# Projections of chunks 2 and 3 between the attention steps of the first stage, and the gated product on GpSimd

## The chip, the cores and the metric

The kernel runs on the 8 cores of one Trainium2 chip, each core on one element of the batch, with no exchange between them. The metric is the device time in microseconds of the slowest core. The trace is of core 1, the slowest of the profiled execution.

## What is computed

Per core: x is 2048 tokens of 1024 channels in float32. One transformer layer, pre-norm:

```
xn = layernorm(x)
q1, k1 = xn Wq1', xn Wk1'   (16 heads x 4)      q2, k2 = xn Wq2', xn Wk2'   (16 heads x 8)
v  = xn Wv'                 (16 heads x 64)
logits = (q1 k1')(q2 k2') * 32**-0.5, causal;   attn = softmax(logits) v
x  = x + attn Wo' + bo
xn2 = layernorm(x)
x  = x + (silu(xn2 Wg'/127) * (xn2 Wu'/127)) (Wd'/127)'     hidden size 3072, integer weights
```

The product of the two small inner products is one inner product of length 32 of expanded queries and keys: Q is (q1 expanded) times (q2 expanded), and K likewise.

## The kernel before

**Layout.** Channels lie on the partitions, tokens along the free axis, and the tokens are cut into four chunks of 512. A 33rd row of Q and K carries the negated row maximum, so the scores leave TensorE already shifted.

**The set-up** (L575 to 675 on TensorE, L829 to 880 on ScalarE, L939 to 1003 on VectorE, L505 to 524 on GpSimd) goes through all four chunks one after the other. For a chunk: the input is cast to bf16 (`cast`, GpSimd; VectorE for chunk 0) and squared (`squares`, ScalarE), TensorE sums both with a matrix of 1/1024 (`stats1`, 16 matmuls), `variance`, `rstd_first`, `centre` (GpSimd) and `normalise` (VectorE, 8 slices) give xn; `project` does 3 x 8 matmuls, ScalarE copies the three results (L859), and `expand` runs 16 times: two matmuls 512 wide, a ScalarE copy into exsc (L865, L868), a VectorE multiplication into Q or K (L994, L996). Between them `values` computes v (L629) for chunks 0, 1 and half of chunk 2. In the loop of chunk c the layer norm of chunk c + 1 is prepared. Chunk 3's loop also has the row maxima of the first two head pairs.

**The attention steps.** Chunk c has 8 head pairs of NK[c] = 4(c + 1) steps, 320 steps in all: 32, 64, 96, 128. A step on TensorE (L860 to 880) is: `scores` of one key tile into S_PS (it waits for the last exponential), `maxima` of a head pair two ahead into A_PS (it waits for the last reduction), `weigh` of the step before, a share of the *fill*, and a second maxima round where one is due. For the last two head pairs of chunks 0 to 2 some or all steps have two rounds. ScalarE does the exponential (L888), VectorE reduces the maxima (`reduce_round`, L963), SP's queue moves maxima and sums between rows and columns.

**The fill** is written out ahead of time (`base_section`, `section`, L135 to 184). Each chunk's section is a list of groups (kind, chunk, index, matmuls, units); TensorE takes share(c, n + 1) - share(c, n) units in step n, which is even over the steps, and a matmul is a unit. Section 0 holds the 12 value groups left over. Section c + 1 holds chunk c's output projection (`wo`), its second layer norm (`mean`, `sq`, `rstd`, `apply`), its 24 pairs `gate` and `up` of 8 matmuls each, and `down` of 24 matmuls; `rest` is empty units, `rb` broadcasts the reciprocal sums of a head pair over rows. The last section runs behind the last step.

Groups use two PSUM banks in turn (F_PS, `BANK_NO`): a group waits until the group two before it has been read (`f_free`). `done_in` says in which step ScalarE and VectorE handle a group: where its last unit falls, and for VectorE's gate and up 3 units later. In a step VectorE does the first reduction, an inversion of sums if due (L1011, L1015), then the groups, then further reductions.

**Gate and up.** ScalarE takes tanh of gate (L920); VectorE computes actg = (th + 1) gate (L1050) and h = 63.5 actg up (L1055), both reading PSUM. The second layer norm is `centre2` on GpSimd (L531, two buffers cen) and `apply` on VectorE (L1047).

**Weights** stream through a ring of 10 tiles of 256 KB on GpSimd's queue (L562, L564), in the order of use; a load waits until TensorE has used the tile ten before (`tile_mm`). Some tiles are stored as bf16 in DRAM (L544) and read back from there.

```
            e.wait_ge(ex_mul, 64)
            e.wait_ge(v_ev, N_VFIRST)
```

These waits (L797) keep the first scores behind all four chunks' projections.

## Time and profile before

| | us |
|---|---|
| median of 3 runs | 1248.26 (1246.52 to 1249.26) |
| the profiled execution | 1247.05 |
| its span on core 1 (cores: 1229.9 to 1245.5) | 1245.5 |
| TensorE busy in it | 1098.8 (88%) |
| VectorE, ScalarE, GpSimd busy | 700.6, 494.9, 306.7 |
| chain of work that ended last | TensorE 72%, VectorE 12%, issue 7%, ScalarE 4%, DMA 4% |

The span is the time from the first to the last instruction of the core. A busy TensorE is not one at its peak: the ends of matmuls are modelled, and the granted clock (PEclk, 1.00 for 2.4 GHz and 0.50 for 1.2 GHz) has to be read beside it. An instruction's row gives what ended the idle time before it.

### The profile page before, as it was taken

The numbers are of one execution on the slowest core, as the hardware profiler recorded it, in microseconds if no ns is written. First come the engines' busy times: TensorE is split into PE (matmuls) and PEld (weight loads), VectorE is DVE, ScalarE is ACT, GpSimd is POOL, SyncE is SP. The second block draws the span as 40 slices with busy tenths as digits, with TensorE's granted clock in tenths as the row PEclk, the third lists the DMA queues.
The fourth block names the chain that finished last, engine by engine and source line by source line (L and its number), as shares of the span: only waits on it lengthen the run. The fifth ranks groups of instructions, "written<-read, shape, count | busy, mean of one in ns | idle before, by whom it ended". The sixth has DMA issues, their size and how long they took to land.

```text
span 1245.5 us, 19864 instructions; the slowest of 8 cores (1229.9 to 1245.5 us)
## 1 busy us (share of the span) xinstructions
PE 1098.8 (88%) x6240; PEld 436.9 (35%) x6240; DVE 700.6 (56%) x917; ACT 494.9 (40%) x636; POOL 306.7 (25%) x471
## 2 busy tenths in 40 slices
PE   2888788798999888988999888987999999889998
PEld 0333234333333333333333333332333333334443
DVE  3455757677555655666666656766777621443321
ACT  3466455244333323534443433644455545211100
POOL 1434400014222222242232221213111111242221
PEclk8899879687999999998999999999999999989999
DMA  9420512052788787739677864504222253434444
GB/s 216 112 68 1 86 39 40 19 74 49 120 130 129 113 130 165 130 70 183 131 146 145 195 136 113 104 9 131 76 87 75 79 146 110 128 127 144 145 149 130
DMA packets 70915, 136.48 MB, mean 110 GB/s; under 512 B 23264, under 2 KB 23392, under 8 KB 70560
## 3 DMA queue, kind: packets, MB, share of 16 engines
q0 software_dynamic: 41232, 107.77, 41.2%
q1 hardware_dynamic: 29584, 27.45, 8.3%
q8 instruction: 56, 0.92, 0.3%
q14 instruction: 43, 0.35, 0.1%
HBM read 142.32 MB, written 29.36 MB: 138 GB/s over the span
## 4 chain that ended last, share of the span: by engine, by line
PE 72%; DVE 12%; issue 7%; ACT 4%; DMA 4%; POOL 1%; DVEq 0%; SPq 0%; ACTq 0%; POOLq 0%
PE ps L775 25%; PE ps L788 12%; PE ps L712 10%; PE ps L693 6%; PE ps L645 5%; DVE mpart L963 5%; PE ps L753 4%; PE ps L596 2%; PE ps L729 2%; PE ps L629 1%; DMA xf<-xT 1%; DVE xn L954 1%; PE ps L659 1%; DMA dcol<-un 1%; DVE h L1055 1%
## 5 line engine op out<-in xcount | busy, mean ns | idle before, releaser
L963 DVE TENSOR_REDUCE mpart<-ps 128x2 f32<-128x1024 f32 (+2 forms) x320 | 340.6, 1064 | 220.2 <-PE ps L645 140.3
L888 ACT ACTIVATE Pt<-ps 128x1024 bf16<-128x1024 f32 (+1 forms) x320 | 286.5, 895 | 401.9 <-PE ps L693 231.7
L775 PE MATMUL ps<-xn,ring 128*128 128x512 bf16 x1536 | 374.2, 383 | 30.4 <-DVE actg L1050 13.8
L775 PEld LDWEIGHTS ps<-xn,ring 128*128 128x128 bf16 x1536 | 146.6, 98 | 222.1 <-issue 66.5
L788 PE MATMUL ps<-h,ring 128*128 128x512 bf16 x768 | 185.9, 389 | 5.5 <-DVE h L1055 3.9
L562 POOL DMA_DIRECT2D ring<-wscr x187 | 100.4, 538 | 350.2 <-PE ps L775 222.7
L712 PE MATMUL ps<-Pt,VO 128*128 128x512 bf16 (+3 forms) x640 | 179.7, 364 | 0.0
L645 PE MATMUL ps<-K,Q 33*128 33x512 bf16 (+3 forms) x640 | 119.0, 365 | 45.2 <-DVE mpart L963 44.5
L693 PE MATMUL ps<-Q,K 33*128 33x512 bf16 (+3 forms) x640 | 118.3, 366 | 9.0 <-ACT Pt L888 6.7
L1050 DVE SCALAR_TENSOR_TENSOR actg<-th,ps 128x512 f32<-128x512 f32 x96 | 65.7, 685 | 86.1 <-ACT th L920 86.1
L788 PEld LDWEIGHTS ps<-h,ring 128*128 128x128 bf16 x768 | 75.2, 100 | 98.0 <-issue 17.6
L920 ACT ACTIVATE th<-ps 128x512 f32<-128x512 f32 x96 | 57.3, 597 | 125.2 <-PE ps L775 124.8
L1055 DVE SCALAR_TENSOR_TENSOR h<-actg,ps 128x512 bf16<-128x512 f32 x96 | 65.7, 684 | 26.5 <-PE ps L775 25.4
L693 PEld LDWEIGHTS ps<-Q,K 33*128 33x128 bf16 x640 | 31.6, 93 | 137.1 <-issue 137.1
L564 POOL DMA_DIRECT2D ring<-wgT x40 | 21.3, 533 | 187.6 <-PE ps L753 117.5
L712 PEld LDWEIGHTS ps<-Pt,VO 128*128 128x128 bf16 x640 | 39.8, 99 | 77.7 <-issue 66.3
L1059 DVE TENSOR_TENSOR resid<-resid,ps 128x512 f32<-128x512 f32 x32 | 21.9, 685 | 78.6 <-PE ps L788 78.4
L753 PE MATMUL ps<-attn,ring 128*128 128x512 bf16 x256 | 62.8, 390 | 0.6 <-DVE resid L1035 0.3
L531 POOL TENSOR_TENSOR cen<-resid,mean 128x512 f32<-128x512 f32 x32 | 42.2, 1332 | 76.4 <-DVE xn L1047 65.1
L645 PEld LDWEIGHTS ps<-K,Q 33*128 33x128 bf16 x640 | 34.1, 95 | 74.7 <-issue 74.5
L659 PE MATMUL ps<-maskrhs_sb,masklhs_sb 64*128 64x64 bf16 x1024 | 59.9, 196 | 0.0
L659 PEld LDWEIGHTS ps<-maskrhs_sb,masklhs_sb 64*128 64x128 bf16 x1024 | 49.1, 100 | 19.1 <-issue 3.5
(76 smaller groups left out, 845.9 us busy)
## 6 DMA issues: line engine op xcount, KB each, us to landing
ring<-wscr POOLq DMA_DIRECT2D x187, 256.0 KB, 3.5
wscr<-ring POOLq DMA_DIRECT2D x80, 256.0 KB, 6.1
ring<-wgT POOLq DMA_DIRECT2D x40, 256.0 KB, 5.6
ring<-wuT POOLq DMA_DIRECT2D x40, 256.0 KB, 5.6
ring<-wdT POOLq DMA_DIRECT2D x40, 256.0 KB, 5.4
xf<-xT SPq DMA_DIRECT2D x8, 1024.0 KB, 10.3
resid<-xT SPq DMA_DIRECT2D x32, 256.0 KB, 7.7
out<-resid SPq DMA_DIRECT2D x32, 256.0 KB, 4.3
```

The lines of the kernel that those rows point to most:

```text
L562: e.dma_start(out=ring[slot], in_=wscr[k // 2][:, k % 2, :]).then_inc(ld_ring[slot], 16)
L645: mm = e.matmul(to[:, hh * 512:hh * 512 + wd], Q33[c][p][p0:p0 + 33, qt * 128:(qt + 1) * 128], K33[p][p0:p0 + 33, rd * 512:rd * 512 + wd], ...
L659: mm = e.matmul(to[:, c0:c0 + 64], masklhs_sb[r, m0:m0 + 128], maskrhs_sb[r, kind * 64:kind * 64 + 64], start=False, stop=(half == 1))
L693: mm = e.matmul(S_PS[:, hh * 512 + off:(hh + 1) * 512], K33[p][p0:p0 + 33, i * 128:(i + 1) * 128], Q33[c][p][p0:p0 + 33, off:512], start=T ...
L712: mm = e.matmul(PV[:, hh * 512 + off:(hh + 1) * 512], VO[:, v0:v0 + 128], Pt[n % 2][:, hh * 512 + off:(hh + 1) * 512], start=(i == 0), sto ...
L753: mm = e.matmul(fb, ring[t % RING][:, k * 128:(k + 1) * 128], attn[k], start=(k == 0), stop=(k == 7))
L775: mm = e.matmul(fb, ring[t % RING][:, k * 128:(k + 1) * 128], xn2[k], start=(k == 0), stop=(k == 7))
L788: mm = e.matmul(fb, ring[t % RING][:, k * 128:(k + 1) * 128], h[8 * j + k], start=(j == 0 and k == 0), stop=(j == 2 and k == 7))
L888: e.activation(Pt[n % 2].rearrange("p (a t) -> p a t", a=2)[:, :, off:512], S_PS.rearrange("p (a t) -> p a t", a=2)[:, :, off:512], AF.Exp ...
L963: e.reduce_max(mpart[G % 2].rearrange("p (a x) -> p a x", a=2)[:, :, qt * 4 + rd:qt * 4 + rd + 1], frm.rearrange("p (a t) -> p a t", a=2)[ ...
L1050: e.scalar_tensor_tensor(act_g[m % 2], th[m % 2], 1.0, fb, ALU.add, ALU.mult).then_inc(f_sem(key), 1)
L1055: e.scalar_tensor_tensor(h[m], act_g[m % 2], 63.5, fb, ALU.mult, ALU.mult).then_inc(f_sem(key), 1)
```

## The change

1. The set-up covers chunks 0 and 1 with their values (NFIRST = 2), then chunk 3's statistics and chunk 2's projection. The first scores wait for that. The maxima of the first two head pairs move into chunk 1's loop. `project` goes by k outside and by weight inside. xb has a buffer for each chunk.
2. Section 0 is written by hand (`slots_of_section0`): 64 expansions of half width (two matmuls 256 wide each) for chunks 2 and 3, eight value groups of chunk 2 and the three projections of chunk 3 in steps 14 to 16. Chunk 3's normalisation is in steps 5 to 12. VectorE handles an expansion one unit late, so the last one of a step in the step behind.
3. Section 1 has the eight value groups of chunk 3 in place of 48 empty units. The residual loads of chunk 0 come together at its start.
4. ScalarE copies up times 63.5 into cen, GpSimd multiplies it with actg into h, from its queue behind the ring load that follows tile `up`. `down` waits for h by thirds.
5. The applies of chunks 1 to 3 on VectorE are placed at rstd + 8 + 8m units.

```diff
@@ planner @@
+NFIRST = 2
+V_LATER = [(c, u) for c in range(NFIRST, NCH) for u in range(8)]
...
+def slots_of_section0():
+    slots = [[] for _ in range(NS[0])]
+    val = [("val", 2, u, 8, 8) for u in range(8)]
+    ex = {c: [("ex", c, m, 2, 1) for m in range(32)] for c in (2, 3)}
+    for n in range(NS[0]):
+        if n >= 8 and n % 4 == 0:
+            slots[n].append(("rb", 0, n // 4 - 2, 4, 1))
+        if n in PJ_SLOTS:
+            slots[n].append(("pj", 3, n - PJ_SLOTS[0], 8, 8))
+            continue
+        e = ex[2] if n < PJ_SLOTS[0] else ex[3]
+        count = 3 if n in EX3_SLOTS else 2
+        slots[n].append(e.pop(0))
+        if n in VAL_SLOTS:
+            slots[n].append(val.pop(0))
+        slots[n] += [e.pop(0) for _ in range(count - 1)]
+    return slots
+
+RSTD_SLOT = 3
+APP_SLOT = 5
+PJ_SLOTS = (14, 15, 16)
+EX3_SLOTS = (3, 7, 11, 13, 23, 27)
+VAL_SLOTS = (2, 5, 8, 10, 18, 21, 24, 28)
...
-        s += [("rest", c, k, 0, 4) for k in range(12)]
+        s += [("val", 3, u, 8, 8) for u in range(8)]
...
-        end = at + (late if alone else 0)
+        end = at + (late if alone else min(late, 1) if kind == "ex" else 0)
+        if kind == "rstd":
+            rstd_at = at
+        elif kind == "apply" and cc > 0:
+            end = rstd_at + 8 + 8 * m
@@ SP @@
+            e.dma_start(out=ident_sb, in_=din["ident"]).then_inc(ld_ident, 16)
             load_x(2)
             load_x(3)
...
-                    if c == 0:
-                        e.wait_ge(ex_mul, 64)
-                        load_resid(0, p)
+                    if c == 1 and p == 0:
+                        wait_bank_read(e, ("ex", 3, 30))
+                        wait_bank_read(e, ("ex", 3, 31))
+                        for m in range(8):
+                            load_resid(0, m)
@@ GpSimd @@
+            def gated(c, m):
+                wait_bank_read(e, ("gate", c, m))
+                wait_bank_read(e, ("up", c, m))
+                e.tensor_mul(h[m], act_g[m % 2], cen[m % 2]).then_inc(h_mul, 1)
...
+                    for m in range(24):
+                        if t == TILE_NO["up", c, m, 0] + RING:
+                            gated(c, m)
@@ TensorE @@
-            for c in range(NCH):
+            for c in range(NFIRST):
                 project(c)
-                if c + 1 < NCH:
-                    stats1(c + 1)
+                stats1(c + 1)
...
+                    if c == 1 and 4 <= j < 12:
+                        if j == 4:
+                            e.wait_ge(ld_mask, 48)
+                            e.wait_ge(p_var, 3)
+                        maxima((j - 4) // 4, j % 4, na, S_PS)
                         na += 1
+            stats1(3)
+            project(2)
...
+                        elif kind == "ex":
+                            j, t0 = m // 2, m % 2 * 256
...
+                            e.matmul(fb[:, 0:256], (Eq1_sb if j % 2 == 0 else Ek1_sb)[:, cs],
+                                     q1k1[:, t0:t0 + 256], start=True, stop=True)
+                            e.matmul(fb[:, 256:512], E2_sb[:, cs], (q2 if j % 2 == 0 else k2)[:, t0:t0 + 256],
+                                     start=True, stop=True).then_inc(exh_mm, 1)
+                            yield
...
-                            if m == 0:
-                                wait_bank_read(e, ("gate", c, 23))
-                                wait_bank_read(e, ("up", c, 23))
                             for j in range(3):
+                                if m == 0:
+                                    e.wait_ge(h_mul, 24 * c + 8 * (j + 1))
...
-            e.wait_ge(ex_mul, 64)
-            e.wait_ge(v_ev, N_VFIRST)
+            e.wait_ge(ex_mul, 16 * NFIRST)
+            e.wait_ge(v_ev, 8 * NFIRST)
@@ ScalarE @@
+                elif kind == "ex":
...
+                    if m // 2 % 2 == 0:
+                        e.activation(exq[k % 4], f_bank(key)[:, 0:256], AF.Copy).then_inc(exh_copy, 1)
...
+                elif kind == "up":
+                    wait_tile(e, "up", c, m)
+                    if m >= 2:
+                        e.wait_ge(h_mul, 24 * c + m - 1)
+                    e.activation(cen[m % 2], f_bank(key), AF.Copy, scale=63.5).then_inc(f_sem(key), 1)
@@ VectorE @@
+                if kind == "ex":
+                    k, j, t0 = 32 * (c - 2) + m, m // 2, m % 2 * 256
+                    e.wait_ge(exh_copy, k + 1)
+                    if j % 2 == 0:
+                        e.tensor_mul(Q33[c][j // 2][:, t0:t0 + 256], exq[k % 4], fb[:, 256:512]
+                                     ).then_inc(f_sem(key), 1)
...
                 elif kind == "gate":
                     e.wait_ge(g_tanh, 24 * c + m + 1)
+                    if m >= 2:
+                        e.wait_ge(h_mul, 24 * c + m - 1)
...
-                elif kind == "up":
-                    wait_tile(e, "up", c, m)
-                    wait_bank_read(e, ("gate", c, m))
-                    e.scalar_tensor_tensor(h[m], act_g[m % 2], 63.5, fb,
-                                           ALU.mult, ALU.mult).then_inc(f_sem(key), 1)
...
+                        if APP_SLOT <= n < APP_SLOT + 8:
+                            normalise(3, n - APP_SLOT)
```

## Rows read from the trace of the kernel before

**Rows 1.** Windows of core 1: us, busy per engine (instructions), PEclk, DMA share, GB/s.

```profile
0.00:168.80 168.80, 119.29 (x496) 43.74 (x496) 89.93 (x123) 82.08 (x121) 56.40 (x51) 0.90 0.42 93
168.80:214.70 45.90, 43.12 (x422) 20.93 (x422) 27.51 (x45) 25.30 (x37) 0.00 (x0) 0.94 0.21 38
214.70:246.30 31.60, 24.32 (x161) 9.73 (x162) 20.43 (x28) 9.61 (x14) 0.00 (x0) 0.68 0.12 23
246.30:260.80 14.50, 12.70 (x74) 4.70 (x71) 9.85 (x14) 6.98 (x8) 0.00 (x0) 0.64 0.03 4
260.80:479.00 218.20, 194.61 (x1193) 78.90 (x1191) 134.46 (x181) 78.57 (x104) 59.83 (x100) 0.96 0.72 112
479.00:1245.50 766.50, 704.77 (x3904) 278.92 (x3902) 418.45 (x529) 292.35 (x354) 190.48 (x320) 0.98 0.50 122
```

**Rows 2.** Timeline of PE in the set-up: start us, us, engine line op, [idle before].

```profile
36.52 6.34 PE L596 MATMUL ps<-xn,wqk 128*128 128x512 bf16 x17 [0.81 <-DVE xn L954]
...
100.86 0.38 PE L612 MATMUL ps<-qk,Ek_sb 128*128 128x512 bf16 x1 [0.90 <-DVE K L996]
...
106.99 5.34 PE L596 MATMUL ps<-xn,wqk 128*128 128x512 bf16 x24 [1.16 <-DVE K L996]
...
168.83 0.61 PE L693 MATMUL ps<-Q,K 33*128 33x512 bf16 x2 [1.99 <-DVE K L996]
```

**Rows 3.** Timeline of DVE in the set-up.

```profile
98.28 1.77 DVE L954 TENSOR_TENSOR xn<-xf,rstd 128x512 bf16<-128x512 f32 x1
99.97 0.74 DVE L996 SCALAR_TENSOR_TENSOR K<-ps,cells_sb,exsc 128x512 bf16<-128x512 f32 x1
...
104.13 0.68 DVE L954 TENSOR_TENSOR xn<-xf,rstd 128x512 bf16<-128x512 f32 x1
...
146.31 0.42 DVE L963 TENSOR_REDUCE mpart<-ps 128x2 f32<-128x256 f32 x1
```

**Rows 4.** Timeline of PE over one attention step of chunk 0.

```profile
182.85 0.23 PE L693 MATMUL ps<-Q,K 33*128 33x128 bf16 x2
...
183.05 0.39 PE L645 MATMUL ps<-K,Q 33*128 33x512 bf16 x2
...
184.41 0.39 PE L693 MATMUL ps<-Q,K 33*128 33x512 bf16 x2
```

**Rows 5.** Timeline of DVE in the steps of chunk 0.

```profile
183.61 1.23 DVE L963 TENSOR_REDUCE mpart<-ps 128x2 f32<-128x1024 f32 x1 [0.71 <-PE ps L659]
...
207.95 0.43 DVE L1015 CAST dexp<-dinv 128x512 bf16<-128x512 f32 x1 [0.17 <-DVE dinv L1011]
...
210.07 0.68 DVE L1030 TENSOR_TENSOR attn<-un,ps 64x512 bf16<-64x512 f32 x1
```

**Rows 6.** The page, its parts 5 and 6.

```profile
L788 PE MATMUL ps<-h,ring 128*128 128x512 bf16 x768 | 185.9, 389 | 5.5 <-DVE h L1055 3.9
L562 POOL DMA_DIRECT2D ring<-wscr x187 | 100.4, 538 | 350.2 <-PE ps L775 222.7
...
L920 ACT ACTIVATE th<-ps 128x512 f32<-128x512 f32 x96 | 57.3, 597 | 125.2 <-PE ps L775 124.8
L1055 DVE SCALAR_TENSOR_TENSOR h<-actg,ps 128x512 bf16<-128x512 f32 x96 | 65.7, 684 | 26.5 <-PE ps L775 25.4
...
L531 POOL TENSOR_TENSOR cen<-resid,mean 128x512 f32<-128x512 f32 x32 | 42.2, 1332 | 76.4 <-DVE xn L1047 65.1
...
resid<-xT SPq DMA_DIRECT2D x32, 256.0 KB, 7.7
```

**Rows 7.** Waits of PE: us in total, times, longest us.

```profile
PE ps L775 <- DVE actg L1050: 13.8, 17, 2.6
...
PE ps L775 <- DVE h L1055: 10.1, 15, 1.4
```

**Rows 8.** Timeline of PE behind a burst of three applies.

```profile
846.37 0.39 PE L645 MATMUL ps<-K,Q 33*128 33x512 bf16 x2 [4.12 <-DVE mpart L963]
```

**Rows 9.** Windows of core 1, columns as in rows 1.

```profile
216.00:224.00 8.00, 5.13 (x45) 2.32 (x43) 5.50 (x7) 3.31 (x5) 0.00 (x0) 1.00 0.21 38
```

More of the change, by code:

```diff
@@ L107 @@
 CARRY = (4, 5, 6, 7)
-V_FIRST = {0: range(8), 1: range(8), 2: range(4), 3: range(0)}
-V_LATER = [(2, u) for u in range(4, 8)] + [(3, u) for u in range(8)]
-N_VFIRST = 20
+NFIRST = 2
+V_LATER = [(c, u) for c in range(NFIRST, NCH) for u in range(8)]
 def a_rounds(G):
@@ L165, in section @@
 def section(n):
+    if n == 0:
+        return [g for slot in SECTION0 for g in slot]
     base = base_section(n)
@@ L214, in share @@
 def share(c, n):
+    if c == 0:
+        return sum(u for slot in SECTION0[:n] for (_, _, _, _, u) in slot)
     total = sum(u for (_, _, _, _, u) in SECTIONS[c])
@@ L577, in stats1 @@
                     e.wait_ge(p_var, c)
+                if c == 3:
+                    e.wait_ge(a_red, 8)
                 for half in range(2):
-                    e.wait_ge(p_cast, 2 * c + half + 1)
+                    if c == 0:
+                        e.wait_ge(p_cast0, half + 1)
+                    else:
+                        e.wait_ge(p_cast, 2 * c + half - 1)
                     for k in range(4 * half, 4 * half + 4):
-                        e.matmul(bank(0), avg_sb, xb[:, k * 512:(k + 1) * 512], start=(k == 0), stop=(k == 7))
+                        e.matmul(bank(0), avg_sb, xb[c][:, k * 512:(k + 1) * 512], start=(k == 0), stop=(k == 7))
                     e.wait_ge(p_sq, 2 * c + half + 1)
@@ L589, in project @@
                     e.wait_ge(ex_mul, 16 * c)
-                for n in range(3):
-                    if c == 0:
-                        e.wait_ge(ld_wqk[n], 16)
-                    for k in range(8):
-                        if n == 0:
-                            e.wait_ge(p_app, 8 * c + k + 1)
+                for k in range(8):
+                    e.wait_ge(p_app, 8 * c + k + 1)
+                    for n in range(3):
+                        if c == 0 and k == 0:
+                            e.wait_ge(ld_wqk[n], 16)
                         mm = e.matmul(bank(4 + n), wqk_sb[n][:, k * 128:(k + 1) * 128],
                                       xn[c % 2][:, k * 512:(k + 1) * 512], start=(k == 0), stop=(k == 7))
-                    mm.then_inc(pj_mm, 1)
+                        if k == 7:
+                            mm.then_inc(pj_mm, 1)
             def expand(c, j):
@@ L615, in values @@
             def values(c, j):
-                per = len(V_FIRST[c])
-                if per == 0:
-                    return
-                steps = 16 // per
-                u, part = j // steps, j % steps
+                u, part = j // 2, j % 2
                 half, t = u // 4, u % 4
@@ L627, in values @@
                         e.wait_ge(v_ev, n - 1)
-                for k in range(8 // steps * part, 8 // steps * (part + 1)):
+                for k in range(4 * part, 4 * part + 4):
                     mm = e.matmul(bank(2 + u % 2), xn[c % 2][:, k * 512 + t * 128:k * 512 + (t + 1) * 128],
@@ L631, in values @@
                                   start=(k == 0), stop=(k == 7))
-                if part == steps - 1:
+                if part == 1:
                     mm.then_inc(v_mm, 1)
@@ L855, in _, with projected @@
             squares(1, 1)
-            for c in range(NCH):
+            def projected(c):
                 for i, dst in enumerate((q1k1, q2, k2)):
@@ L859, in _ @@
                     e.activation(dst, bank(4 + i), AF.Copy).then_inc(pj_ev, 1)
+            for c in range(NFIRST):
+                projected(c)
                 for j in range(16):
@@ L868, in _ @@
                         e.activation(exsc[1], b, AF.Identity, bias=cells[:, C_KROW:C_KROW + 1]).then_inc(ex_copy, 1)
-                    per = len(V_FIRST[c])
-                    if per and j % (16 // per) == 16 // per - 1:
-                        u = j // (16 // per)
+                    if j % 2 == 1:
+                        u = j // 2
                         half, t = u // 4, u % 4
@@ L985, in _ @@
             na = 0
-            for c in range(NCH):
+            for c in range(NFIRST):
                 for j in range(16):
@@ L1020, in section_vec @@
                 kind, c, m = key
-                if kind in ("rest", "rstd", "val"):
+                if kind in ("rest", "rstd", "up", "val", "pj"):
                     return
```

129 lines of the change are left out of this document (81 added, 48 removed).

## The prediction

> **What bounds the kernel now.** First the busy times by stretch [rows 1]. Up to 168.8 us lies the set-up: layer norm, projections and expansions of the four chunks, TensorE busy for 119 us. Then come the 320 attention steps: steps 0 to 23 in 45.9 us (1.91 each, TensorE busy 43.1), 24 to 31 in 31.6, the light start of chunk 1 in 14.5, and from there on TensorE is busy for nine tenths. So the set-up and the steps around 214 to 261 us hold the idle time, and a change pays where it empties those without slowing what is dense.
>
> Next the set-up on TensorE's timeline [rows 2]: chunk 2's projection starts at 106.99 and the first scores at 168.83, so chunks 2 and 3 take 61.8 us there. VectorE is the partner in it [rows 3].
>
> Then one attention step on TensorE [rows 4]: scores at 182.85, maxima at 183.05, behind them weighing and three value matmuls, the next scores at 184.41. VectorE starts its reduction of the maxima at 183.61, 0.76 us after the scores started [rows 4, 5], and nothing on TensorE wants that reduction before the next step's maxima. This is what the change alters.
>
> **Set-up, part by part.** The sum is made against the profiled execution's own 1247.05 us, which is 1.2 under the median 1248.26.
>
> Chunk 1's loop ends at 106.99 - 1.16 = 105.8 on TensorE [rows 2]. Projection by k instead of by weight: now 17 matmuls remain after chunk 0's last normalised slice, 6.3 us [rows 2]; then 3 remain. The next statistics wait for chunk 1's late input, so I take 2.5 of the 6 (ends 0 and 5). Chunk 1's loop takes in eight maxima rounds: the reductions of 0.42 to 1.23 us (256 to 1024 wide [rows 3, 5]) are 6.6 us on a VectorE that there already does an expansion (0.74) and a slowed normalisation, so +6 (ends 4 and 8). Behind it come 16 statistics and 24 projection matmuls at 5.34/24 = 0.216 [rows 2], 8.7 us. First scores: 105.8 - 2.5 + 6 + 8.7 = 118. **Set-up: -50** (ends -47 and -53). On the queues: SP loads the identity (32 KB) ahead of chunk 2's input and issues the eight residual loads together at the start of chunk 1 instead of one per head pair; they are wanted only after eight value groups, so they cost nothing, and without that cover one landing, 7.7 us [rows 6]. GpSimd casts without waiting for the statistics, and its ten first ring loads come in step 12 instead of the set-up, over 100 us before the first use.
>
> **Steps 0 to 23.** They lose 72 value matmuls (-15.6 us) and get 47 half-width expansions of two matmuls (+10.3 at half of 0.216 each), six value groups (+10.4) and 24 projection matmuls (+5.2): TensorE alone would need 56 us, not 46. VectorE's 27.5 us [rows 1] gets 47 multiplications and eight normalisations of 0.68 [rows 3]; a 256-wide multiplication lies between 0.34 (half of 0.68) and 0.68, and the 256-wide reduction of 0.42 [rows 3] is nearest. That makes 53 us. Neither is the bound I expect, which is a loop between them. There are two banks, each is released by VectorE's multiplication, and the last expansion of a step is multiplied only behind the next step's reduction. The other expansion of that step wants this bank. So a step lasts: scores and maxima until the reduction starts 0.76, reduction 0.83 (mean of four widths), multiplication 0.41, handover 0.14 to 0.15 (a product ends at 100.71, the expansion behind it starts at 100.86 [rows 2, 3]), the second expansion 0.22, in all **2.4 us**, where TensorE's own work is 1.65 (1.91 less three value matmuls, plus four half-width ones). A value group wants the same bank, so such a step is 2.15 (the 2.4 without its last expansion) + 1.73 + 0.22 = 4.1; a third expansion adds 0.4; a projection step is 3.0. Sum: 10 x 2.4 + 5 x 2.8 + 6 x 4.1 + 3 x 3.0 = 72. In front of the awaited multiplication come eight normalisations (5) and four inversions of 0.75, dexp with its reciprocal [rows 5] (3); the bank of three row-broadcasts needs two products of 0.68 [rows 5] (4); ScalarE's two rstd operations, taken at 0.6 each like its tanh, cost 1, and the weighing that follows the fill in every second step of four 0.4 x 6 (2). **87 us, +41** (ends: 56, TensorE alone, and 115, below).
>
> **Steps 24 to 31.** Two reductions each, with the second round of maxima behind the last expansion: each gets 0.6 to 0.7, two of them also a value group behind a broadcast. **+8.5** (ends +1 and +16).
>
> **Chunk 1's fill.** Values of chunk 3 replace 48 empty units by 64 matmuls of 0.216 = 13.8 us. The stretch 246.3 to 260.8 runs with TensorE's clock at 0.64 [rows 1] and light steps, part of which is now filled and not added. **+8** (ends 0 and 14).
>
> **Gate and up.** VectorE loses 96 products of 0.684; ScalarE gets 96 copies near the 0.6 us of its tanh, on an engine that is busy for 36 to 38% there [rows 1, 6]; GpSimd gets 96 products near its subtraction of 1.33 [rows 6]. TensorE now waits 10.1 us for h in the gates, 3.9 in the down part and 13.8 for actg [rows 6, 7]. The bank of up is now free after a ScalarE copy in its own step, not a VectorE product three units late, and the down part waits for h by thirds: I take 12 of the 28 (ends 0 and 20). GpSimd's queue: behind the last step a pair of tiles lasts 16 x 0.216 = 3.5 us on TensorE and needs two load issues of 0.54 [rows 6] and one product, 2.4; with a store issue 3.0. The ring of ten tiles covers a load that is issued 1 us late. Without that cover it is the third rival. **-12.**
>
> Does GpSimd slow VectorE? Beside GpSimd's cast the normalisation, with two operands in SBUF, takes 1.77 us instead of 0.68, while the multiplication with one operand in PSUM that follows takes 0.74 as ever [rows 3]. The reductions and actg read PSUM, so I cost this at nothing. The Trainium skill, "SBUF — State Buffer", section "Who interferes with whom", has an exclusive lock that takes a VectorE instruction with two SBUF inputs or in a two-port mode, and not one with a single SBUF input. By it only the small dexp casts would be caught here.
>
> **The applies of chunks 1 to 3** are spread, one each 8 units from rstd on. Today they come in threes, and one such burst keeps TensorE waiting for 4.12 us [rows 8]. There are six in attention. **-7** (ends -2 and -12).
>
> **Sum:** -50 + 41 + 8.5 + 8 - 12 - 7 = -11.5, so 1235.6, and 1.2 more against the median: **1237 us**.
>
> **Rivals.** (1) *The first stage hides its work.* If ScalarE's and VectorE's orders let the multiplications slip into idle time, steps 0 to 23 take 66 instead of 87, about a sixth over TensorE's 56. For it: both engines have that much room. Against: the order on VectorE is fixed, and a bank cannot be reused before. It gives -32.5, **1216**.
>
> (2) *TensorE's clock falls in the first stage; slower than before.* From 216 to 224 us it was busy 5.13 of 8 us at 2.4 GHz, the granted clock then fell, and over steps 24 to 31 its mean is 0.68 [rows 1, 9], which mixes 2.4 and 1.2 GHz. My plain step is busy for about the same share. At 1.2 GHz fifteen steps get longer by 0.6, six value steps by 2.3 and three projection steps by 1.7 (their matmuls doubled): +28, steps 0 to 23 take 115 us, and the kernel **1265**. It decides from a stage of 138 us: the set-up gives 50, the two later parts 19, chunk 1 takes 8, which leaves 61 over today's 77.5. I expect 127. Against it: value groups and projections are dense, and today's steps 0 to 23 had a clock of 0.94 [rows 1]. The Trainium skill, "TensorE: Matmul & The Clock Gate", section "A second HAM failure mode: psum-queue depth-cycling", says that a TensorE pausing often between groups while cycling through PSUM banks can swing between both clocks; it speaks against this change, and by it the sum would be this rival's.
>
> (3) *GpSimd becomes late.* If its product sits behind load issues so that ring loads are late by 0.5 us for each of 24 pairs behind the last step, 12 us come on top and the 12 gained are gone: **1261**.
>
> (4) *It doesn't do what it says:* first scores at 130 rather than 118, because chunk 3's statistics wait for its squares and casts: **1249**.
>
> **From cases to numbers.** About 0.2% is what a measurement of this kernel can tell from no change, so 1245.8 to 1250.8 is the same. Forecast 0.45, own range 1224 to 1249; rival 1: 0.22; rival 2: 0.18; rival 3: 0.08; rival 4: 0.07. Faster: 0.38 + 0.22 + 0.01 + 0.05 (from the milder ends of rivals 3 and 4) = 0.66. Slower: 0.02 + 0.17 + 0.05 = 0.24. Same: the other 0.10. The range reaches from somewhat below rival 1 to rival 2, **1210 to 1265**.
>
> **What would show it.** First scores at 115 to 122 us. Steps 0 to 23 in 80 to 95 us, with the expansion line waiting for the K and Q multiplications: under 70 is rival 1, over 105 with the clock near 0.5 rival 2. Chunk 1's steps some 8 us longer. h gone from TensorE's waits, and no ring wait above today's in the tail, else rival 3. No 4 us wait of the maxima near the applies. A stage 0 of under 80 us, or one over 138, would make the prediction wrong.

## The result, and the profile after

The changed kernel takes 1258.3 us (median of four runs), the kernel before 1247.4 beside it: ratio 1.009, 95% interval 1.007 to 1.011. It is **slower by 0.9%**, where the prediction had 1237 and called faster the likeliest. The time lies inside the range, the sign is wrong. In some executions the cores of a die ran at a lower clock throughout and took longer (1338.9 us in one of after, over 1370 in two of e1's four), and every ratio here leaves those out.

The profiled execution of after took 1257.9 us, span 1256.1, on core 6. Its windows, cut at the first scores, at steps 24 and 32 and at the starts of chunk 2 and the tail (us, busy per engine, clock, DMA share, GB/s):

```profile
0.00:117.65 117.65, 83.39 (x376) 32.60 (x378) 59.27 (x83) 55.23 (x78) 41.06 (x34) 0.96 0.41 106
117.65:218.52 100.87, 72.28 (x517) 31.72 (x517) 51.48 (x101) 46.14 (x89) 12.78 (x18) 0.73 0.21 35
218.52:266.69 48.17, 32.89 (x189) 12.82 (x188) 25.99 (x42) 16.19 (x31) 0.00 (x0) 0.54 0.01 2
266.69:512.56 245.87, 219.63 (x1330) 90.61 (x1327) 130.26 (x171) 104.49 (x144) 91.79 (x124) 0.94 0.65 109
512.56:1072.54 559.98, 528.39 (x3150) 205.11 (x3148) 324.94 (x392) 293.41 (x364) 198.55 (x277) 0.98 0.51 122
1072.54:1256.10 183.56, 170.11 (x756) 72.43 (x753) 45.57 (x66) 39.88 (x63) 86.68 (x115) 0.98 0.44 138
```

Against [rows 1]: the set-up went from 168.8 to 117.65, as forecast. Steps 0 to 23 went from 45.9 to 100.9, steps 24 to 31 from 31.6 to 48.2, and no engine is busy for more than 72% of either. TensorE's clock fell from 0.94 to 0.73 and from 0.68 to 0.54. So the stage holds both waits and a slow clock. What TensorE waits for in it (us in total, times, longest):

```profile
PE ps L802 <- DVE K L1139: 15.6, 11, 3.1
PE ps L802 <- DVE Q L1136: 13.1, 15, 1.6
PE ps L700 <- DVE mpart L1069: 5.3, 7, 1.0
PE ps L810 <- DVE K L1139: 2.8, 3, 1.0
```

L802 is the expansion, L810 the values, L1136 and L1139 the multiplications that release their bank. One plain step (step 1) on the three engines, in order of time (L771 weighs, L995 and L997 are ScalarE's copies):

```profile
120.02 0.34 PE L750 MATMUL ps<-Q,K 33*128 33x384 bf16 x2 [0.32 <-ACT Pt L973]
120.25 0.42 DVE L1136 TENSOR_TENSOR Q<-exsc,ps 128x256 bf16<-128x256 bf16 x1 [1.43 <-ACT exsc L995]
...
120.70 0.69 DVE L1069 TENSOR_REDUCE mpart<-ps 128x2 f32<-128x512 f32 x1
120.82 0.27 PE L802 MATMUL ps<-qk,Ek_sb 128*128 128x256 bf16 x1 [0.23 <-DVE Q L1136]
...
121.31 0.41 DVE L1136 TENSOR_TENSOR Q<-exsc,ps 128x256 bf16<-128x256 bf16 x1
...
121.86 0.27 PE L802 MATMUL ps<-qk,Ek_sb 128*128 128x256 bf16 x1 [0.66 <-DVE Q L1136]
...
122.24 0.59 PE L771 MATMUL ps<-Pt,VO 128*128 128x512 bf16 x2
...
122.76 0.28 PE L750 MATMUL ps<-Q,K 33*128 33x256 bf16 x2
```

The expansion at 121.86 waits for the second multiplication of Q, which belongs to the step before and stands behind this step's reduction on VectorE. That is the loop of the prediction, and at its price: 2.4 us, and 0.4 for a weighing that stands behind the fill, as in this step, against 2.74. The eight matmuls of a value group at either clock:

```profile
124.94 1.89 PE L810 MATMUL ps<-wv,xn 128*128 128x512 bf16 x8 [0.96 <-DVE K L1139]
...
136.40 3.57 PE L810 MATMUL ps<-wv,xn 128*128 128x512 bf16 x8 [1.05 <-DVE K L1139]
```

Six of the eight value groups of the stage take 3.57 us on this core, two take 1.89.

What the clock alone costs can be read by setting cores beside each other, for they run the same instructions in the same execution, and their clocks fall at different steps. Steps 2 and 10, first on core 1, then on core 7:

```profile
121.09:127.54 6.45, 6.03 (x27) 2.28 (x28) 1.77 (x3) 1.30 (x4) 1.05 (x1) 0.51 0.01 4
160.90:165.65 4.75, 3.26 (x28) 1.59 (x28) 2.28 (x4) 1.29 (x4) 0.00 (x0) 1.00 0.00 0
```

```profile
121.14:125.35 4.21, 3.25 (x27) 1.59 (x27) 1.77 (x3) 1.08 (x4) 1.06 (x1) 1.00 0.01 2
157.93:164.57 6.64, 5.68 (x27) 2.12 (x26) 2.28 (x4) 1.49 (x4) 0.00 (x0) 0.54 0.00 0
```

VectorE's work is equal to the hundredth (1.77 and 2.28 us). The core whose clock is low in a step is 2.24 us longer in step 2 and 1.89 in step 10, and in step 10 it is the other core than in step 2.

The third part, on the page:

```profile
L1169 DVE SCALAR_TENSOR_TENSOR actg<-th,ps 128x512 f32<-128x512 f32 x96 | 65.8, 686 | 132.6 <-ACT th L1024 132.0
L579 POOL TENSOR_TENSOR h<-actg,cen 128x512 bf16<-128x512 f32 x96 | 122.8, 1279 | 4.3 <-ACT cen L1021 2.0
L1021 ACT ACTIVATE cen<-ps 128x512 f32<-128x512 f32 x96 | 57.5, 599 | 84.1 <-PE ps L856 83.9
```

ScalarE's copy costs 0.599 us and GpSimd's product 1.28, as taken (0.6, and 1.33 from [rows 6]). VectorE's actg, 685 ns before, takes 686 beside it, so the reading of [rows 3], that an operand in PSUM is spared, held. The tail has not grown, so the rival of a late GpSimd is out.

### The profile page after: what moved, and what is told of

It reads as the page before. It is cut to its first block, busy times and chain, and to the rows that moved or that the text cites. A ratio compares the mean times of both kernels' runs of the same rounds, so it can differ in the third digit from the quotient of the medians.

```text
span 1256.1 us, 20551 instructions; the slowest of 8 cores (1242.8 to 1256.1 us)
## 1 busy us (share of the span) xinstructions
PE 1106.7 (88%) x6304; PEld 445.3 (35%) x6304; DVE 637.5 (51%) x853; ACT 555.3 (44%) x764; POOL 430.9 (34%) x567
## 4 chain that ended last, share of the span: by engine, by line
PE 74%; DVE 9%; issue 6%; DMA 4%; ACT 4%; SPq 1%; POOL 1%; DVEq 0%; ACTq 0%; POOLq 0%
PE ps L856 26%; PE ps L868 11%; PE ps L771 11%; PE ps L750 6%; PE ps L700 5%; PE ps L834 4%; DVE mpart L1069 4%; PE ps L810 3%; DMA xf<-xT 3%; PE ps L714 1%; PE ps L845 1%; DMA dcol<-un 1%; PE ps L684 1%; ACT Pt L973 1%; DVE actg L1169 1%
## 5 line engine op out<-in xcount | busy, mean ns | idle before, releaser
L610 POOL DMA_DIRECT2D ring<-wscr x187 | 103.1, 552 | 270.3 <-PE ps L856 138.2
L868 PE MATMUL ps<-h,ring 128*128 128x512 bf16 x768 | 182.3, 383 | 1.9 <-DVE resid L1173 1.6
L771 PE MATMUL ps<-Pt,VO 128*128 128x512 bf16 (+3 forms) x640 | 180.8, 366 | 0.0
L579 POOL TENSOR_TENSOR h<-actg,cen 128x512 bf16<-128x512 f32 x96 | 122.8, 1279 | 4.3 <-ACT cen L1021 2.0
L1021 ACT ACTIVATE cen<-ps 128x512 f32<-128x512 f32 x96 | 57.5, 599 | 84.1 <-PE ps L856 83.9
L771 PEld LDWEIGHTS ps<-Pt,VO 128*128 128x128 bf16 x640 | 39.9, 99 | 75.8 <-issue 64.6
```

What stands on the lines that cost most here:

```text
L579: e.tensor_mul(h[m], act_g[m % 2], cen[m % 2]).then_inc(h_mul, 1)
L610: e.dma_start(out=ring[slot], in_=wscr[k // 2][:, k % 2, :]).then_inc(ld_ring[slot], 16)
L771: mm = e.matmul(PV[:, hh * 512 + off:(hh + 1) * 512], VO[:, v0:v0 + 128], Pt[n % 2][:, hh * 512 + off:(hh + 1) * 512], start=(i == 0), sto ...
L868: mm = e.matmul(fb, ring[t % RING][:, k * 128:(k + 1) * 128], h[8 * j + k], start=(j == 0 and k == 0), stop=(j == 2 and k == 7))
```

## The experiments

All segments below are from one profiled execution each, cut by one mark: the first scores, then the start of ScalarE's copy of the weighed values at steps 24, 32, 96 and 192, and at the end of the steps. That mark lies 1 to 3 us behind the scores of the step, so the stage reads 79.9 before and 152.2 after, instead of 77.5 and 149.0. "Clock" is the mean over the stage. Ratios are to the kernel before, with 95% intervals. A and B are before and after.

The table has the slowest core. Over all eight cores, with the same marks, the stage spreads within one execution: 77.9 to 79.9 in A, 150.4 to 153.2 in B, 131.5 to 134.3 in e1, 133.0 to 136.2 in e8, 135.0 to 140.4 in e10, 118.5 to 124.1 in e15. A difference of 2 or 3 us between two single cores shows nothing.

```
                       ratio                   set-up stage clock chunk1 chunk2 chunk3 tail
A before                                       168.8   79.9  .83  230.4  282.5  298.1  185.8
B after                1.009 (1.007 to 1.011)  117.7  152.2  .67  242.7  270.3  289.6  183.6
e3 stage alone         1.027 (1.025 to 1.029)  115.2  153.4  .67  245.4  280.4  302.7  182.2
e4 gates alone         0.991 (0.989 to 0.992)  171.6   78.7  .87  222.8  277.6  299.8  183.5
e5 applies alone       0.987 (0.985 to 0.989)  169.5   79.8  .83  230.6  272.6  289.7  185.2
e6 gates and applies   0.977 (0.975 to 0.979)  170.1   79.8  .83  222.9  269.1  287.9  184.6
e7 values in chunk 1   1.015 (1.013 to 1.017)  169.0   83.5  .66  246.5  279.4  298.4  185.8
e1 own step            0.992 (0.989 to 0.995)  115.1  134.2  .72  241.7  270.3  291.6  183.1
e2 dense               1.004 (1.002 to 1.005)  115.3  148.5  .75  242.9  268.6  290.2  185.7
e8 own step, dense     0.995 (0.994 to 0.997)  117.6  136.2  .75  241.9  270.3  289.1  181.1
e9 multiply first      0.994 (0.992 to 0.996)  117.5  136.3  .70  241.8  270.3  289.3  181.2
e10 gaps filled        0.996 (0.995 to 0.998)  116.6  140.4  .78  241.6  270.7  288.6  182.0
e11 more filled        1.004 (1.003 to 1.005)  116.5  144.9  .81  241.8  271.7  288.2  184.1
e12 before, filled     0.999 (0.998 to 1.000)  168.0   82.8  .89  227.9  280.3  299.7  184.6
e13 no multiply        0.976 (0.973 to 0.978)  116.6  111.8  .82  243.2  270.4  289.1  184.0
e14 ScalarE frees bank 0.990 (0.988 to 0.993)  115.7  130.1  .73  243.1  270.3  291.9  184.6
e15 multiply later     0.985 (0.983 to 0.987)  117.2  120.6  .77  242.4  270.6  292.0  184.8
e16 much later         0.983 (0.982 to 0.985)  116.9  125.9  .73  242.7  270.3  288.9  181.0
```

### Which part gives what

**e3: B without the gate/up part and the spread applies.**

```diff
-        elif kind == "apply" and cc > 0:
-            end = rstd_at + 8 + 8 * m
+            e.scalar_tensor_tensor(h[m], act_g[m % 2], 63.5, fb, ALU.mult, ALU.mult)
```

> The changed kernel without its gate/up part (h on VectorE as before, down waits for all of h) and without the spread applies. By the prediction's terms of -12 and -7: 1277 us, all of the difference behind the stage of chunk 0. If the gates or the applies gave nothing: 1258 to 1265.

Ratio 1.027. The two parts left out are worth 0.0183 of the time, 23 us, in B; the moved projections alone cost the kernel 34.

**e4: A with the gate/up part.**

```diff
-                    e.scalar_tensor_tensor(h[m], act_g[m % 2], 63.5, fb, ALU.mult, ALU.mult)
+                    e.activation(cen[m % 2], f_bank(key), AF.Copy, scale=63.5)
+                e.tensor_mul(h[m], act_g[m % 2], cen[m % 2])    (GpSimd)
```

> The kernel before with only the gate/up part: ScalarE copies up, GpSimd multiplies, down waits for h by thirds. By the prediction's term: -12 us, 1235; TensorE's waits for h (14 us) gone and those for actg (14 us) no longer. If an earlier wait only takes the place of the one removed: -3 to 0, 1244 to 1247, with more wait for actg. If GpSimd is late for the ring: slower than 1247, with waits of TensorE for ring loads.

Ratio 0.991, 11 us, near the forecast -12. Chunk 1 gets 7.6 us shorter, and chunk 2 4.9 on these two cores, or 2.3 by the medians of eight (279.9 and 277.6).

**e5: A with the spread applies.**

```diff
+        elif kind == "apply" and cc > 0:
+            end = rstd_at + 8 + 8 * m
```

> The kernel before with only the third part of the change: the applies of chunks 1 to 3 are put at 8 + 8m units after rstd. The prediction gave this term -7 us (ends -2 and -12). The difference of after and the kernel with the first stage alone (24.4 us) less that of the gate/up part alone (13 to 14 us) leaves -11, most of it in the segments of chunks 2 and 3. Theory of the prediction (one residue of the 4.12 us wait for each of three chunks): 1241, ratio 0.995. Theory of the difference: 1236, ratio 0.991. A rival, that the parts only help each other (the applies are worth something only where the gate chain is short): 1246 or more, ratio 0.999.

-16 us: the prediction's -7, and its end of -12, were too small. TensorE's wait for the maxima in steps 96 to 319, first in A and then in e5:

```profile
PE ps L645 <- DVE mpart L963: 23.0, 18, 4.1
```

```profile
PE ps L649 <- DVE mpart L967: 10.8, 15, 1.5
```

12 us of waits are gone, and the longest is 1.5 where it was 4.1 [rows 8]. Where the other 4 of the 16 us lie is not shown.

**e6: A with both, nothing moved.** Edit: e4's and e5's together.

> The kernel before with the gate/up part and the spread applies, and no projection moved. Alone the two gave -11 and -16 us (ratios 0.9908 and 0.9872); both together in the changed kernel, against the kernel with the first stage alone, 24. If they add up: 1218 to 1222, ratio 0.977 to 0.980, faster than before, than the changed kernel and than the multiply in its own step (0.992), and the moved stage then costs 35 us of the changed kernel's time. If they share their gain (the same wait of chunks 2 and 3), 1226 to 1230.

The gains add up. 1218.5 us is the fastest of all kernels here that compute the whole result, 29 under A and 40 under B.

**e7: A with only chunk 3's values moved from the first stage into chunk 1.**

```diff
-        return [("val", c, u, 8, 8) for (c, u) in V_LATER]
+        return [g for u in range(4, 8) for g in
+                [("val", 2, u, 8, 8)] + [("rest", 0, 100 + k, 0, 1) for k in range(16)]]
-        s += [("rest", c, k, 0, 4) for k in range(12)]
+        s += [("val", 3, u, 8, 8) for u in range(8)]
```

> The kernel before with only the values of chunk 3 moved from the first stage into the fill of chunk 1 (in the place of twelve empty entries), four groups of values left in the first stage at their old pace with empty entries between them. It measures the chunk-1 term by itself: the segment from step 32 to step 96, 230.4 us before. The prediction's term was +8 (0 to +14), after and the kernel with the first stage alone measured +12 and +15. If the fill alone does it, the segment becomes 242 to 246 and the first stage gets shorter by 8 x 8 matmuls of 0.22 us at most (-14) if TensorE binds there, and by less, or longer, if the clock falls further for the want of work; the whole 1240 to 1256. If the +12 to +15 came from the clock that the long first stage leaves behind or from something else of the move, the segment stays within 4 us of 230.

Chunk 1 takes 16 us more for 64 matmuls, 0.25 each: the empty entries had hidden nothing. And the stage they left got longer, though TensorE has 64 value matmuls less in it: by 3.6 on these two cores, by 2.0 by the medians of eight (81.9 and 79.9), with every core of e7 (81.3 to 83.5) above every core of A. Its two parts, steps 0 to 23 and 24 to 31:

```profile
169.00:219.50 50.50, 40.94 (x379) 19.66 (x386) 28.89 (x49) 24.38 (x33) 0.00 (x0) 0.74 0.15 37
219.50:252.50 33.00, 21.12 (x141) 8.97 (x142) 20.80 (x27) 8.30 (x12) 0.00 (x0) 0.55 0.07 19
```

The clock went from 0.94 and 0.68 [rows 1] to 0.74 and 0.55. The missing matmuls are worth 64 x 0.216 = 13.8 us, but TensorE's busy time fell by only 6.6 (from 68.67 to 62.06), since those that are left ran longer, and its waits for the maxima grew by 7.7 (from 8.2 to 15.9). No instruction was added; the stage got longer with the lower clock. Why the clock fell earlier is not shown by itself: before it fell TensorE had less work and longer waits.

### What holds the first stage

**e1: B with every expansion multiplied in its own step.**

```diff
-        end = at + (late if alone else min(late, 1) if kind == "ex" else 0)
+        end = at + (late if alone else 0)
```

> VectorE multiplies every expansion in its own step instead of the last one behind the next reduction. Theory (a loop over the deferred multiplication, which opens gaps on TensorE, in which the clock then falls): plain steps go from 2.4 to about 1.9 us, the stage of chunk 0 from 149 us to 100 to 118, TensorE's mean clock in it from about 0.7 to over 0.85, the kernel to 1210 to 1227 us. Rival A (the two-stage hand over TensorE, ScalarE, VectorE is too slow whatever the order): the stage stays above 135 us and the kernel within 10 us of 1258. Rival B (VectorE now stands at an expansion that is not there yet and makes the maxima late): maxima wait for reductions and the stage gets longer than 149.

The stage falls by 18 us to 134, the whole to 0.992 of A. Step 1 in it, from its scores to the next:

```profile
117.46 0.34 PE L750 MATMUL ps<-Q,K 33*128 33x384 bf16 x2 [0.32 <-ACT Pt L973]
...
118.27 0.27 PE L802 MATMUL ps<-qk,Ek_sb 128*128 128x256 bf16 x1 [0.23 <-DVE Q L1136]
...
118.60 0.27 PE L802 MATMUL ps<-qk,Ek_sb 128*128 128x256 bf16 x1
...
119.92 0.40 PE L750 MATMUL ps<-Q,K 33*128 33x256 bf16 x2
```

The second expansion comes 0.33 us behind the first, not 1.04, and the step is 2.46, not 2.74 (2.03 on the three cores whose clock stayed at 1.00 in it). But the stage missed the 100 to 118 expected. VectorE now stands 39 us for ScalarE's copies, where it stood 10 in B:

```profile
DVE Q L1136 <- ACT exsc L995: 25.4, 15, 4.3
DVE K L1139 <- ACT exsc L997: 13.6, 12, 4.1
```

**e2: B with the expansions of steps that hold nothing else issued three times**, the same for **e8** on e1:

```diff
+                            for _ in range(2 if (c, m) in TRIPLE else 0):
+                                e.matmul(fb[:, 0:256], ...)
+                                e.matmul(fb[:, 256:512], ...)
```

> In the expansion-only steps of chunk 0 the first expansion is written three times (four more half-width matmuls, 0.44 us at 2.4 GHz, in the gap before the second expansion's bank is free); the result is the same. Clock theory (the stage is 23 us over the forecast because TensorE runs at 1.2 GHz in the gaps): mean clock of steps 0 to 23 from about 0.7 to over 0.85, the stage from 149 to 130 to 140 us, the kernel 1240 to 1250. Rival (the 23 us are waits that have nothing to do with the clock): the added matmuls are hidden or are added, stage 149 to 157 us, kernel 1258 to 1266, whatever the clock does.

> After with every expansion multiplied in its own step, and the expansions of the steps that hold nothing else issued three times over (four more half-width matmuls each, same result), so TensorE has more to do and every other engine the same. Clock theory: the stage of chunk 0, 134 us with the multiply in its own step at a clock of 0.79 and 0.58, falls by about the 4 us that tripling brought in after, to 127 to 131, with the clock at 0.85 and over; the whole 1226 to 1234. Rival, that with the multiply in its own step TensorE's work is on the path: the stage grows by up to 0.43 us for each such step, to 138 to 142, the whole 1241 to 1245.

On B, more work made the stage 3.7 us shorter (4.2 by the medians of eight cores), as the clock theory has it, by less than it said. On e1 neither theory came true: 2.0 longer on the slowest core and 1.1 by the medians (133.6 and 134.7), with the clock up from 0.72 to 0.75. The spreads of the two overlap, so that is no change that can be told, for some 7 us of added matmuls.

**e10 and e11: e1 with matmuls of zero weights where TensorE waits** (e11: four more at i = 2):

```diff
+                        for q in range(8 if c == 0 and i == 3 else 0):
+                            e.matmul(PV[:, q % 2 * 512:q % 2 * 512 + 512], zero, masklhs_sb,
+                                     start=False, stop=False)
```

> After with every expansion multiplied in its own step, and in the step i = 3 of each head of chunk 0 eight matmuls of 512 columns with weights of zero, that add zero to the bank of the weighed values, issued ahead of the fill where TensorE stands up to 3 us for VectorE's multiply; 64 matmuls of 0.21 us at the full clock, and no other engine gets any work. It parts the clock from the loop: the waits on VectorE stay as they are. Clock theory (the shortfall of the stage is TensorE at 1.2 GHz after these gaps): the clock of the stage rises from 0.79 and 0.58 to 0.9 or over and the stage falls from 134 to 108 to 122, although work is added; the whole 1210 to 1226. Loop theory (the waits on VectorE are the shortfall and the clock only fills them): the stage stays within 3 us of 134 or grows by up to 14, the whole 1235 to 1250.

> The same with four further such matmuls in the step i = 2. Clock theory: as the run beside it, or a few us better where the clock there still falls (stage 105 to 122). Loop theory: 3 to 7 us worse than the run beside it.

The two parts of the stage in e1 and in e10:

```profile
115.10:205.00 89.90, 68.73 (x532) 32.59 (x532) 52.14 (x104) 46.80 (x91) 12.61 (x18) 0.79 0.22 39
205.00:249.30 44.30, 29.98 (x182) 13.53 (x181) 26.71 (x44) 15.63 (x30) 0.00 (x0) 0.58 0.01 2
```

```profile
116.60:207.20 90.60, 74.01 (x581) 35.78 (x580) 51.87 (x104) 46.48 (x92) 12.69 (x18) 0.85 0.25 39
207.20:257.00 49.80, 34.55 (x197) 15.24 (x196) 26.97 (x44) 15.42 (x31) 0.00 (x0) 0.65 0.01 2
```

The clock rose, the stage got 6 us longer, and 11 with still more work (5 and 12 by the medians). On e1 extra work doesn't pay: about 14 us of matmuls (64 at 0.21) cost 5 to 6, so over half of them fell into gaps or were paid by the clock, but not all.

**e12: A with such matmuls in its steps 20 to 31** (four each at i = 2 and 3).

> The kernel before with four matmuls of 512 columns and zero weights in the steps i = 2 and 3 of the last three heads of chunk 0 (steps 20 to 31), where its clock falls to 0.68 and TensorE waits for the reduce of the maxima. Steps 24 to 31 take 31.6 us before; at 2.4 GHz the same steps would take some 26. Clock theory: they take 26 to 29 with the clock at 0.9 or over and the kernel is 2 to 6 us faster, 1240 to 1243. Rival: the added matmuls stand in the loop from reduce to maxima, and the steps take 33 to 36, the whole 1248 to 1252.

Steps 24 to 31 took 34.5 on the slowest core instead of 32.5, with the clock at 0.80 instead of 0.68, the rival's value; the ratio, 0.999, can't be told from no change. But the cores differ. Core 2, the slowest, and then cores 1 and 7, on which the clock held at 1.00:

```profile
216.40:250.87 34.47, 25.20 (x170) 10.82 (x173) 20.24 (x27) 9.47 (x15) 0.00 (x0) 0.80 0.07 18
```

```profile
218.24:248.05 29.81, 19.68 (x173) 9.38 (x173) 20.14 (x27) 9.49 (x15) 0.00 (x0) 1.00 0.08 20
```

```profile
219.03:248.83 29.80, 19.68 (x173) 9.37 (x173) 20.13 (x27) 9.47 (x14) 0.00 (x0) 1.00 0.08 21
```

With the same instructions, the clock alone is worth 4.7 us in these eight steps. Where the filling holds it, they take 2.7 us less than on the slowest core of A, though work was added; on most cores it doesn't hold. (A's core 2, whose clock fell later, has 29.9 us at 0.83.)


**e9: e1 with the multiplication ahead of the inversion and the normalisation on VectorE** (chunk 0).

```diff
                         for key in done_in(c, n - SLOT0[c], late=3):
                             section_vec(key)
+                        if c == 0 and n in INVERT:
+                            invert_sums(INVERT[n])
```

> After with every expansion multiplied in its own step, and in the steps of chunk 0 VectorE multiplies the expansions ahead of the inversion of the sums and of the normalisation of chunk 3 instead of behind them. In the trace with the multiply in its own step TensorE stands 2.8 to 3.1 us for the multiply of the first expansion at about every fourth step, where the step of three expansions is also the one with the maxima's last reduction, the inversion (0.20 and 0.47 wait and 0.43) and a normalisation (0.68). If this order of VectorE is the loop, each of about six such gaps loses 1.5 to 2 us and the stage of chunk 0 falls from 134 to 120 to 126, the clock rises with it, the whole is 1222 to 1230. If the gaps come from the chain through ScalarE, or go on to the next wait, the stage stays at 131 to 135 and the whole at 1234 to 1239.

The stage stayed (136). The long waits went from 3.1 to 2.1 us, and TensorE then stood for maxima, broadcasts and their rows: the order only moved the wait.

**e13: e1 without the multiply.** Left out is the second factor of Q and K of chunks 2 and 3; ScalarE writes the first into place.

```diff
-                        e.activation(exq[k % 4], f_bank(key)[:, 0:256], AF.Copy)   (then VectorE)
+                        e.activation(Q33[c][j // 2][:, t0:t0 + 256], f_bank(key)[:, 0:256], AF.Copy)
+                            .then_inc(f_sem(key), 1)
```

> After with every expansion in its own step, and the multiply by the second factor left out: ScalarE writes the first factor of chunks 2 and 3 straight into Q and K and that frees the bank; TensorE's instructions are the same. If the round trip over VectorE is what still holds the stage, it falls from 134 to 105 to 118, with the clock at 0.9 or over because the gaps go. If TensorE's own work at a low clock is the path, it stays at 128 to 135. The whole 1210 to 1222 in the first case, 1231 to 1240 in the second.

At the same work on TensorE the stage falls from 134 to 112, and the clock rises from 0.72 to 0.82 by itself. So it is the way over VectorE that holds the stage: its order, its work (54.7 us busy in the stage instead of 78.9), or both. This run doesn't part them.

**e14: e1, but ScalarE copies both factors and frees the bank.** Same result as B.

```diff
-                        e.activation(exq[k % 4], f_bank(key)[:, 0:256], AF.Copy).then_inc(exh_copy, 1)
+                        e.activation(exw[k % 4], f_bank(key), AF.Copy).then_inc(f_sem(key), 1)
-                        e.tensor_mul(Q33[...], exq[k % 4], fb[:, 256:512]).then_inc(f_sem(key), 1)
+                    e.tensor_mul(dst, exw[k % 4][:, 0:256], exw[k % 4][:, 256:512])
```

> The same result as after: ScalarE copies both factors of an expansion (512 columns, 0.60 us by the copies of the values instead of 0.38) into one of four buffers and frees the bank, and VectorE multiplies from there, so TensorE's next fill no longer waits for VectorE. Loop theory: stage 112 to 125, the whole 1216 to 1230, faster than with the multiply in its own step (134, 1236). Rival, that the reduce of the maxima or the clock holds the stage and the bank only follows: 130 to 137, the whole 1232 to 1240.

130, the rival's value, though VectorE also has 7 us less to do (71.6 instead of 78.9), as its multiplications now read bf16 operands from SBUF. VectorE still stands for the copies, in front of the next reduction:

```profile
DVE Q L1139 <- ACT exw L997: 26.0, 17, 4.7
DVE K L1139 <- ACT exw L999: 15.6, 19, 4.8
```

**e15: e14 with eight buffers and each multiplication up to a step later**; **e16** up to two.

```diff
-        end = at + (late if alone else 0)
+        end = at + (late if alone or kind == "ex" else 0)      (e16: 2 * late)
```

> As with ScalarE copying both factors and freeing the bank, but with eight buffers and each multiply up to one step later, behind the next maxima, so that VectorE no longer stands for the copy in front of the multiply (in the trace with four buffers it stands 42 us for 64 of these copies, with the multiply in its own step 39). Theory after the runs so far: the loop has two halves, VectorE in order behind ScalarE's copy and TensorE in order behind VectorE's release; only with both gone does the stage fall, from 134 (own step) and 130 (bank freed by ScalarE) towards the 112 without the multiply; with 20 to 29 us of multiplies still on VectorE some 113 to 121, the whole 1217 to 1226. Rival, that it is VectorE's added busy time (without the multiply it has 28 us less of it) that holds the stage: 127 to 133, the whole 1231 to 1239.

> The same with the multiply up to two steps later. Theory: as the run beside it, within 3 us, since one step is enough for the copy to be done. Rival (added busy time): the same as its own 127 to 133.

e15's stage is 120.6, in the theory's 113 to 121 (the whole 1229.8, above its 1226). VectorE no longer stands for the copies (0.3 us) but for the next maxima:

```profile
DVE mpart L1071 <- PE ps L714: 44.6, 27, 4.2
...
DVE K L1139 <- ACT exw L999: 0.3, 1, 0.3
```

VectorE's work hardly changes from e14 to e15 (71.6 and 69.1 us), so the 9 us between these two stages (8 by the medians) are the order's. e16's slowest core has 125.9, but over all cores it has 121.7 to 125.9 and e15 118.5 to 124.1, medians 123.4 and 121.5: within the 3 us expected. Both beat A; neither beats e6.

## Why the prediction was wrong

**The step that failed** is the size of the term "Steps 0 to 23: 87 us, +41" with its companion "Steps 24 to 31: +8.5", which were added up from prices at TensorE's full clock alone. The mechanism was right, a loop between TensorE and VectorE through two banks. But the two took 100.9 and 48.2, together 149 instead of 127, and these 22 us turned -11.5 into a loss. The runs say where they lie.

- *At full clock the steps came out as priced.* Steps 0 to 2 and 15 to 19 of the profiled core, then the rest of steps 0 to 23:

```profile
117.65:126.98 9.33, 6.28 (x62) 3.06 (x62) 4.12 (x8) 5.55 (x12) 6.17 (x6) 1.00 0.01 3
185.80:201.09 15.29, 11.64 (x111) 6.02 (x111) 9.30 (x18) 7.93 (x15) 1.77 (x3) 1.00 0.77 141
126.98:185.80 58.82, 42.09 (x261) 17.42 (x262) 29.58 (x58) 25.10 (x48) 4.84 (x9) 0.62 0.16 21
201.09:218.52 17.43, 12.27 (x87) 5.23 (x87) 8.48 (x17) 7.55 (x15) 0.00 (x0) 0.71 0.02 3
```

  The prediction's prices give 2.4 + 2.8 + 4.1 = 9.3 for the first and 3.0 + 3.0 + 2.8 + 4.1 + 2.4 = 15.3 for the second (2.8 is a plain step with its weighing behind the fill), before inversions and row broadcasts. Single steps err both ways: step 17 took 1.9, step 19 3.8. All of the excess of steps 0 to 23, 13.9 us, lies in the other sixteen, at mean clocks of 0.62 and 0.71.
- *The clock fell in the rest, and that costs by itself.* A value step at the low clock is 1.9 to 2.2 us longer on one core than on another that runs the same instructions, close to rival 2's 2.3. Six of the eight value steps of the stage had it on the profiled core. That is an estimate of 11 to 13 of the 22 us from these steps alone. How the other 9 to 11 part into clock and waits is not shown. Rival 2 had this mechanism right, at 0.18, with 138 us as the point from which it decides; its 115 us for steps 0 to 23 was too much, as it had every step at the low clock.
- *The waits bring the clock down.* It rises when waits are taken away (0.67, 0.72, 0.77, 0.82 in B, e1, e15, e13), with the same matmuls (in e13 and e15 the same count on TensorE as in e1). Extra work raises it too, but paid only on B (e2), not on e1 (e8, e10, e11).
- *The loop itself was real, and avoidable.* Taking the multiplication out of the next step gives 18 us back (e1); taking the bank and the copy out of VectorE's order gives 14 more (e15: 120.6), a part of which may be VectorE's cheaper multiplications; leaving the multiplication out gives 9 more (e13: 111.8). The first of these is a wait that the prediction had counted in its 87 us, so its 18 us are no part of the missed 22; in all of them is also what the clock gains when a wait goes. The prediction's rival 1, a stage that hides its work (1216), was not reached even so.

By the Trainium skill, "TensorE: Matmul & The Clock Gate", section "A second HAM failure mode: psum-queue depth-cycling", a TensorE that pauses often between groups while it cycles through banks swings between its two clocks. The trace agrees: two banks in turn, pauses of 0.2 to 3.1 us, and a granted clock that goes between 1.00 and 0.50, with eight value matmuls in 1.89 us at the one and 3.57 at the other.

The other terms:

- *Set-up* -50: measured -51.2, at 117.65 where 118 was said.
- *Chunk 1's fill* +8: +15 (e3), +16 (e7). Its end of 14 was the right price, 64 matmuls at full cost (13.8), and the credit for the light stretch at a clock of 0.64 was wrong: the fill lengthened those steps.
- *Gate and up* -12: 11 (e4).
- *Applies* -7: 16 alone, some 12 in B (the 23 between e3 and B, less the 11 of e4). One row of 4.12 us [rows 8] was taken for the pattern; the bursts also delay the maxima in shorter waits, 12 us in all.
- *Sum.* -11.5, -1.2 for the set-up, +22 for the stage, +7 for the fill, -4 for the last two parts: +12, from terms measured in different executions; the two profiled ones differ by 10.8.

Better than all is to leave the projections where they were: e6. In the set-up they took 51 us with VectorE and ScalarE working beside TensorE; between attention steps that are themselves a chain over three engines they cost 72, and 15 in chunk 1.

## What to carry to other kernels

When work is moved into a stage with idle engines, count who releases its buffers and behind what, on each in-order engine: here a release behind the next reduction cost 18 us, and the wait for a copy in front of it 8 to 9 more (e14 to e15). Price such a stage also at the lower clock, for waits bring it down, and look at several cores of one execution: where their clocks differ in the same step, they give the clock's price directly; and price each part of a change alone, since two good parts (-29 us together) were hidden by one bad one.

## What was not expected of the hardware

- Taking 64 matmuls out of a stage made it 2 to 3.6 us longer, with a lower clock of TensorE (e7).
- Cores that run the same instructions in the same execution were granted different clocks in the same step, and a step took 4.21 us on one and 6.45 on another (B, step 2).
- GpSimd's product of two SBUF tiles 512 wide (1.28 us, 96 of them) left VectorE's actg, with one operand in PSUM, as it was (685 ns before, 686 after). The Trainium skill, "SBUF — State Buffer", section "Who interferes with whom", spares a VectorE instruction with a single SBUF input, outside the two-port modes; the trace agrees.
- VectorE's multiplication 256 wide takes 418 ns with one operand in PSUM and 286 to 327 with both bf16 operands in SBUF, in e15, where the copy of 512 columns is then on ScalarE.
